# Early-fusion layer: latent keys and values, patch gathers on ScalarE, and a new fixed order of every engine

### Which function is being tuned?

```python
# x: 16 images (3, 96, 96); txt: (16, 77, 256); E = 256, 16 heads of 16, latent 128, INNER = 1024
tok = einsum('bnd,de->bne', patchify(x, 16), W) + b            # 36 patches of 768 numbers each
h = concatenate([cls, tok], 1) + pos
h = layernorm(h) * gamma + beta                                # 37 rows per image
h = concatenate([h, txt], 1)                                   # 114 rows per image
# attention on xn = layernorm(h), causal, over all 114 rows
k_eff = (W_dq.T @ W_uq.T @ W_uk).reshape(16, 16, 128)
v_eff = transpose((W_uv.T @ W_o.T).reshape(128, 16, 16), (1, 0, 2))
c_kv = xn @ W_dkv.T                                            # 128 numbers per token
q = (xn @ W_dq.T @ W_uq.T).reshape(16, 114, 16, 16)
attn = softmax(causal(einsum('bqhl,bkl->bhqk', q . k_eff, c_kv) / sqrt(16)))
h = h + einsum('bhql,hld->bqhd', attn @ c_kv, v_eff)
# feed-forward network: inputs of each product rounded to 8-bit steps per row, weights to -1, 0, 1 times a scale
gate = silu(bitlinear(layernorm(h), w_gate)); up = bitlinear(layernorm(h), w_up)
h = h + bitlinear(gate * up, w_down)
```

### Which lines change?

1. Keys and values: `w_qkv` is replaced by `w_q` and by two factors. A new step `project_lat` makes `latT`, 128 numbers for each token, from `xnT` and the transposed `W_dkv`; keys and values are then one matmul deep from `latT` and `kv_eff`. The fold of `W_dkv` into the weights is gone, and a transpose of it is new.
2. The gather of patches is an ACT copy instead of a GpSimd multiplication by ones.
3. `nmax`, `nmax_p`, `rsum`, `y`, `fx`, `fq`, the statistics and the embedding's small tiles get two buffers, one per image of a pair. Semaphores that counted several steps are split, one per step.
4. The order of each engine's list is new. All engines' calls are written out for the start and the end, and the loop (`i` from 2 to 6) holds the attention of pair `i` and the FFN of pairs `i - 2` and `i - 1`. Rounding of the FFN's input stays on DVE in every pair.
5. Loads: embedding weights first, the query weights behind the rows, `w_down` behind the first three gathered pairs of patches, text of pair 1 by itself on ACT's queue, and one semaphore per FFN matrix.

```diff
-        w_qkv = sb("w_qkv", [P, EK, 3 * E])
+        w_q = sb("w_q", [P, EK, E])
+        dkvT = sb("dkvT", [P, EK, LAT])
...
+        latT = sb("latT", [P, 2 * T])
...
-            sp.dma_start(query[:], w_query).then_inc(ld_query, 16)
+            sp.dma_start(w_emb[:], tok_w.rearrange("(k p) e -> p k e", p=P)).then_inc(ld_emb, 16)
             load_patches(0, ld_pat[0])
-            sp.dma_start(w_emb[:], tok_w.rearrange("(k p) e -> p k e", p=P)).then_inc(ld_emb, 16)
             sp.dma_start(rows[0:FULL], tok_rows[0:FULL]).then_inc(ld_row, 16)
             sp.dma_start(rows[FULL:ROWS], tok_rows[FULL:ROWS]).then_inc(ld_row, 16)
+            sp.dma_start(query[:], w_query).then_inc(ld_query, 16)
...
-                pool.tensor_tensor(pat3[:, t - WHOLE].rearrange("p k (m r) -> p m k r", m=GROUP),
-                                   pat[:, first:first + GROUP, :, x * B_AT:x * B_AT + IMG],
-                                   ones[:, 0:IMG].rearrange("p (m k r) -> p m k r", m=1, k=1)
-                                   .broadcast_to([P, GROUP, PK, IMG]), ALU.mult).then_inc(s_pat, 1)
...
+                act.copy(pat3[:, t - WHOLE].rearrange("p k (m r) -> p m k r", m=GROUP),
+                         pat[:, first:first + GROUP, :, x * B_AT:x * B_AT + IMG]).then_inc(s_pat, 1)
...
+            def evac_lat(i):
+                act.wait_ge(s_lat_ps, i + 1)
+                if i is not 0:
+                    act.wait_ge(s_k_ps, i)
+                    act.wait_ge(s_v_ps, i)
+                act.copy(latT[:], M0[:, 0:2 * T]).then_inc(s_lat, 1)
...
+            def turn_dkv():
+                pe.wait_ge(ld_ident, N_IDENT)
+                pe.wait_ge(ld_attn, N_ATTN)
+                for k in range(EK):
+                    mm = pe.transpose(U_ps[:, k * LAT:(k + 1) * LAT], dkv_sb[:, k * P:(k + 1) * P], ident[:])
+                mm.then_inc(dkvT_ps, 1)
...
+                for k in range(EK):
+                    mm = pe.matmul(M0[:, 0:2 * T], dkvT[:, k], xnT[:, k], start=k == 0, stop=k == EK - 1)
+                mm.then_inc(s_lat_ps, 1)
...
+                    mm = pe.matmul(M1[:, f * 2 * T:(f + 1) * 2 * T], kv_eff[:, f * P:(f + 1) * P], latT[:],
+                                   start=True, stop=True)
...
-                    for k in range(EK):
-                        mm = pe.matmul(M0[0:T, x * E:(x + 1) * E], xnT[:, k, x * T:(x + 1) * T],
-                                       w_qkv[:, k, 2 * E:3 * E], start=k == 0, stop=k == EK - 1)
+                    mm = pe.matmul(M0[0:T, x * E:(x + 1) * E], latT[:, x * T:(x + 1) * T], kv_eff[:, E:2 * E],
+                                   start=True, stop=True)
...
-            for k, ps in enumerate((U_ps, G_ps)):
-                pe.matmul(ps[:], dkv_sb[:, k * P:(k + 1) * P], kv_eff[:], start=True, stop=True).then_inc(wkv_ps, 1)
...
+            with pe.Fori(2, PAIRS - 1) as i:
+                pe.wait_ge(s_fxT, i * 2 - 2)
+                gate(i - 2, 1, 0)
                 scores(i, 0)
...
+                pe.wait_ge(s_hid, i * 4 - 6)
+                up(i - 2, 1, 0)
+                values(i - 1, 1, 1)
+                pe.wait_ge(s_ga, i * 4 - 5)
+                gate(i - 2, 1, 1)
+                pe.wait_ge(s_yT, i * 2)
+                project_v(i)
                 scores_T(i, 0)
+                pe.wait_ge(s_v, i + 1)
                 transpose_max(i, 0)
...
+                pe.wait_ge(s_hid, i * 4 - 5)
+                up(i - 2, 1, 1)
                 add_max(i, 0)
```

More of the change, by code:

```diff
@@ L466, in _ @@
[L466 to L479, removed]
+            embed_root(0)
+            ln1_root(0)
+            embed_root(1)
@@ new lines, in _ @@
+            evac_v(0)
+            evac_q(0)
+            evac_const()
+            round_weights(0, wg_f)
+            gather_patches(3)
+            evac_max(0, 0)
+            gather_patches(4)
+            exp(0, 0, 0)
+            exp(0, 0, 1)
+            round_weights(1, wu_f)
+            evac_yT(0, 0)
+            evac_xnT(1)
+            evac_max(0, 1)
+            evac_q(1)
+            evac_lat(1)
+            gather_patches(5)
+            exp(0, 1, 0)
+            exp(0, 1, 1)
+            evac_k(1)
@@ new lines, in _ @@
+            evac_xnT(7)
+            evac_fxT(5, 0)
+            tanh(5, 0, 0)
+            evac_max(6, 1)
+            exp(6, 1, 0)
+            tanh(5, 0, 1)
+            exp(6, 1, 1)
+            evac_q(7)
+            evac_lat(7)
+            evac_k(7)
+            evac_fxT(5, 1)
+            evac_yT(6, 1)
+            quant(5, 0)
+            tanh(5, 1, 0)
+            evac_max(7, 0)
+            tanh(5, 1, 1)
+            evac_v(7)
+            exp(7, 0, 0)
+            exp(7, 0, 1)
+            evac_hT(5, 0)
@@ new lines, in _ @@
+            quant(5, 1)
+            evac_yT(7, 0)
+            evac_hT(5, 1)
+            evac_fxT(6, 0)
+            tanh(6, 0, 0)
+            tanh(6, 0, 1)
+            evac_max(7, 1)
+            exp(7, 1, 0)
+            evac_fxT(6, 1)
+            exp(7, 1, 1)
+            tanh(6, 1, 0)
+            evac_yT(7, 1)
+            tanh(6, 1, 1)
+            quant(6, 0)
+            evac_fxT(7, 0)
+            evac_hT(6, 0)
+            tanh(7, 0, 0, S_ps[:, 0])
+            quant(6, 1)
+            tanh(7, 0, 1, S_ps[:, 2])
@@ new lines, in _ @@
+            embed_norm(0)
+            ln1_stat(0, 0)
+            ln1_stat(0, 1)
+            ln1_aggr(0)
+            ln1_norm(0, 0)
+            ln1_norm(0, 1)
+            embed_stat(1)
+            ready_halves()
+            sum_abs(2, wd_f)
+            ready_bias3()
+            weight_scales()
+            embed_aggr(1)
+            row_max(0, 0, 0)
+            row_max(0, 0, 1)
+            embed_centre(1)
+            embed_norm(1)
+            ln1_stat(1, 0)
+            ternary(0, wg_f, wg)
@@ new lines, in _ @@
+            ln1_stat(1, 1)
+            ln1_aggr(1)
+            embed_stat(2)
+            embed_aggr(2)
+            ln1_norm(1, 0)
+            ln1_norm(1, 1)
+            row_max(0, 1, 0)
+            row_max(0, 1, 1)
+            attn_sum(0, 0)
+            embed_stat(3)
+            attn_out(0, 0)
+            ln2_stat(0, 0)
+            embed_centre(2)
+            embed_norm(2)
+            ln2_aggr(0, 0)
+            embed_aggr(3)
+            embed_centre(3)
+            embed_norm(3)
@@ new lines, in _ @@
+            ternary(1, wu_f, wu)
+            ln1_stat(2, 0)
+            ln1_stat(2, 1)
+            centre(0, 0)
+            embed_stat(4)
+            input_max(0, 0)
+            embed_aggr(4)
+            ln1_aggr(2)
+            embed_centre(4)
+            row_max(1, 0, 0)
+            row_max(1, 0, 1)
+            input_step(0, 0)
+            ternary(2, wd_f, wd)
+            ln1_norm(2, 0)
+            input_inverse(0, 0)
+            embed_stat(5)
+            input_round(0, 0)
+            embed_norm(4)
@@ new lines, in _ @@
+            attn_sum(6, 1)
+            attn_out(6, 1)
+            up(5, 1, 0)
+            gate(5, 1, 1)
+            input_inverse(6, 0)
+            up(5, 1, 1)
+            hidden_max(5, 1)
+            hidden_step(5, 1)
+            hidden_inverse(5, 1)
+            hidden_scale(5, 1)
+            ln2_stat(6, 1)
+            row_max(7, 1, 0)
+            input_round(6, 0)
+            ln2_aggr(6, 1)
+            centre(6, 1)
+            row_max(7, 1, 1)
+            attn_sum(7, 0)
+            ffn_out(5, 0)
@@ new lines, in _ @@
+            input_max(6, 1)
+            attn_out(7, 0)
+            gate(6, 0, 0)
+            ffn_out(5, 1)
+            input_step(6, 1)
+            ln2_stat(7, 0)
+            input_inverse(6, 1)
+            up(6, 0, 0)
+            gate(6, 0, 1)
+            ln2_aggr(7, 0)
+            input_round(6, 1)
+            centre(7, 0)
+            up(6, 0, 1)
+            hidden_max(6, 0)
+            hidden_step(6, 0)
+            hidden_inverse(6, 0)
+            gate(6, 1, 0)
+            hidden_scale(6, 0)
@@ new lines, in fold_kv, with sum_weights @@
+            def fold_kv():
+                pe.wait_ge(ld_attn, N_ATTN)
+                pe.wait_ge(wq_sb, 1)
+                for k in range(EK):
+                    pe.matmul(G_ps[:, 0:E], uk_sb[:, k], wqT[:, k], start=k == 0, stop=k == EK - 1)
+                for k in range(EK):
+                    mm = pe.matmul(G_ps[:, E:2 * E], uv_sb[:, k], oT_sb[:, k], start=k == 0, stop=k == EK - 1)
+                mm.then_inc(keff_ps, 1)
+            def sum_weights():
+                pe.wait_ge(wabs, 3)
+                pe.matmul(WSUM_PS, ones[:], w_abs[:, 0:3], start=True, stop=True).then_inc(wsum, 1)
@@ L1024, in scores @@
                 mask_chunks(0)
-                if x == 0 and n is not 0:
+                if x == 0:
                     pe.wait_ge(s_k, i * 2 + 2)
+                    pe.wait_ge(s_q, i + 1)
                 for f in range(HALVES):
@@ new lines, in _ @@
+            pe.wait_ge(keff_sb, 1)
+            sum_weights()
+            scores(0, 0)
+            pe.wait_ge(wscale, 1)
```

(181 more changed lines are left out.)

1111 lines of the change are left out of this document (563 added, 548 removed).

### Where does the old version spend its time?

The page is one execution under the profiler, slowest core; times in us unless marked ns, Lnnn a source line. Parts: engine busy times, 40 slices in busy tenths (PEclk is TensorE's granted clock), DMA queues, the critical chain, the costliest instruction groups (busy, mean ns, idle before and its releaser), DMA issues.

```text
span 275.8 us, 7240 instructions
## 1 busy us (share of the span) xinstructions
PE 223.2 (81%) x2795; PEld 165.8 (60%) x2795; DVE 187.3 (68%) x411; ACT 137.9 (50%) x198; POOL 70.8 (26%) x211
## 2 busy tenths in 40 slices
PE   3396784598966999899989989998999899877625
PEld 3164562485744868486767657684776777554415
DVE  0132389614877587877896787878769977777871
ACT  2113743441352275657565664846575566556541
POOL 3011025402441322232323142232323221231300
PEclk9999998769999799999999999999999999999977
DMA  7996610000000010000000000000000000000001
GB/s 222 331 380 203 193 35 0 1 2 12 18 7 17 8 29 2 21 19 0 17 0 17 0 17 0 17 0 17 17 0 17 0 17 2 19 17 4 17 0 35
DMA packets 8835, 11.92 MB, mean 43 GB/s; under 512 B 1396, under 2 KB 6804, under 8 KB 8818
## 3 DMA queue, kind: packets, MB, share of 16 engines
q1 hardware_dynamic: 8225, 11.42, 13.0%
q10 hardware_dynamic: 593, 0.26, 0.4%
HBM read 9.36 MB, written 1.87 MB: 41 GB/s over the span
## 4 chain that ended last, share of the span: by engine, by line
PE 53%; DVE 20%; ACT 15%; issue 5%; DMA 3%; POOL 2%; ACTq 1%; DVEq 0%; POOLq 0%
PE M L977 7%; PE S_ps L1038 5%; PE GU_ps L1126 5%; PE GU_ps L1105 5%; PE GU_ps L1133 5%; ACT prob L540 4%; PE M L994 4%; DVE hs L767 4%; ACT th L555 4%; PE GU_ps L960 3%; DMA ident_h<-consts 3%; DVE hid L761 3%; ACT kT L525 3%; PE GU_ps L1119 3%; PE M L960 3%
## 5 line engine op out<-in xcount | busy, mean ns | idle before, releaser
L704 DVE TENSOR_REDUCE nmax<-S_ps 114x8 f32<-114x912 f32 x32 | 33.9, 1100 | 7.5 <-PE S_ps L1029 7.5
L977 PE MATMUL M<-xnT,w_qkv 128*128 128x228 f32 x120 | 30.6, 405 | 3.0 <-ACT xnT L514 3.0
L555 ACT ACTIVATE th<-GU_ps,xs 114x512 f32<-114x512 f32 x29 | 19.9, 687 | 21.1 <-PE GU_ps L1105 21.1
L977 PEld LDWEIGHTS M<-xnT,w_qkv 128*128 128x128 f32 x120 | 25.2, 217 | 6.1 <-ACT xnT L514 3.4
L540 ACT ACTIVATE prob<-S_ps 114x912 f32<-114x912 f32 x32 | 27.9, 928 | 1.2 <-PE S_ps L1054 1.2
L404 POOL TENSOR_TENSOR h<-h,y 114x256 f32 (+1 forms) x16 | 11.6, 727 | 60.7 <-DVE y L712 60.7
L755 DVE SCALAR_TENSOR_TENSOR ga<-th,GU_ps 114x512 f32<-114x512 f32 x29 | 19.9, 685 | 5.0 <-ACT th L555 4.9
L559 ACT ACTIVATE hq<-hid,hs 114x1024 f32<-114x1024 f32 x16 | 18.4, 1150 | 9.6 <-DVE hs L777 8.9
L1068 PE MATMUL M<-prob,vone 114*32 114x114 f32 x512 | 17.5, 266 | 6.9 <-ACT prob L540 6.3
L761 DVE TENSOR_TENSOR hid<-ga,GU_ps 114x512 f32<-114x512 f32 x29 | 19.9, 688 | 4.3 <-PE GU_ps L1119 2.6
L563 ACT ACTIVATE hT<-GU_ps 128x912 bf16<-128x912 f32 x15 | 14.0, 930 | 14.3 <-PE GU_ps L1126 14.3
(11 more groups left out here) (156 smaller groups left out, 446.4 us busy)
## 6 DMA issues: line engine op xcount, KB each, us to landing
pat<-patches SPq DMA_DIRECT2D x8, 303.0 KB, 8.6
out<-res SPq DMA_DIRECT2D x16, 112.0 KB
h<-txt SPq DMA_DIRECT2D x1, 1078.0 KB
wg_f<-w_gateT SPq DMA_DIRECT2D x1, 1024.0 KB, 11.0
wu_f<-w_upT SPq DMA_DIRECT2D x1, 1024.0 KB, 13.0
wd_f<-w_downT SPq DMA_DIRECT2D x1, 1024.0 KB, 15.4
w_emb<-tok_w SPq DMA_DIRECT2D x1, 768.0 KB, 7.2
attn<-w_attn SPq DMA_DIRECT2D x1, 640.0 KB, 9.1
```

The lines of the kernel that those rows point to most:

```text
L555: act.activation(th[0:T, x, n], banks[n][0][0:T], ACT.Tanh, scale=xs[0:T, x, 2:3]).then_inc(s_th, 1)
L704: dve.tensor_reduce(nmax[0:T, p * 2 * HPB:(p + 1) * 2 * HPB].rearrange("p (j c) -> p j c", j=2), S_ps[0:T, p * 2:p * 2 + 2, 0:HPB * T].rea ...
L977: mm = pe.matmul(bank[:, f * 2 * T:(f + 1) * 2 * T], w_qkv[:, k, s * E + f * P:s * E + (f + 1) * P], xnT[:, k], start=k == 0, stop=k == EK ...
```

### How fast was the old version?

| what | value |
|---|---|
| time, median of 3 | 279.3 us (278.95 to 281.14) |
| profiled execution | 277.63 us, its span 275.8 us |
| TensorE (PE) busy | 223.2 us, 81% |
| VectorE (DVE) busy | 187.3 us, 68% |
| ScalarE (ACT) busy | 137.9 us, 50% |
| GpSimd (POOL) busy | 70.8 us, 26% |
| mean granted clock of TensorE | 0.962 |
| chain that ended last | PE 53%, DVE 20%, ACT 15%, issue 5%, DMA 3% |
| first product of patches begins | 13.30 us, behind the load of the constants (8.63 us) |
| first normalised rows, both images | 0.75 us from 23.03 us |
| write of the token rows of images 4 to 15, first two tiles (DVE `tokn`), x1 in the chain | 3.15 us from 68.47 us |

### What happened to the run time?

Faster: a run takes 8.9% less time than it did.

The changed kernel takes 254.55 us (253.3 to 254.95, four runs) against 279.12 us: a ratio of 0.911, 95% interval 0.908 to 0.915, so 24.6 us or 8.9% less. The profiled execution has a span of 252.5 us, 23.3 us less than the 275.8 us of before.

What follows compares the result with a forecast made beforehand. TensorE sets the pace in the middle, but not alone; no engine is full before or after. Terms 5 + 3.5 + 2 + 11 + 1.5 = 23 us take 279.3 to about 256, some hidden: 257 us, 8 in 10 between 247 and 267.

Steps and rivals of the forecast that it cites:

- The gathers off GpSimd, 5 us: Start: gathers leave GpSimd for ScalarE, about 0.8 us each there; slow VectorE normalisations and token write shrink, removing about 5 us.
- Two matmuls less per pair, 0.9 us of each period: Middle, TensorE: keys and values need two f32 matmuls fewer per pair, worth about 0.9 us; TensorE then needs 22.35 us.
- Less idle time in the middle through double buffers and order, period 23.4 us: Middle: TensorE's idle 1.87 us falls to about 1 us; period 1.7 us less, 11 us over six and a half pairs.
- The start earlier by 3.5 us: Start: product of the first patches no longer waits for constants, starting near 9.5 us, not 13.3 us; 3 to 4 us.
- 1 to 2 us of gain: End: the drain, a chain of VectorE and ScalarE, stays; 1 to 2 us, entered in the sum as 1.5 us.
- A better clock in the start, 2 us: Start: fewer holes should avoid part of the low granted clock on TensorE, about 2 us.
- The way to a slower kernel, 283 us: Fixed engine orders: differing arrivals return holes in every pair, longer drain eats the start's gain; 283 us, slower given 0.03.

### Why was the prediction right, and where its terms were not?

The forecast was 257 us (247 to 267), the measured time 254.55 us. The main cause of the gain is the new order of the lists. With only the gathers moved to ScalarE the old kernel took 273.83 us, 5.2 us less; with the gathers and the latent step in the old order, and the copy of the latent numbers placed well, it took 276.81 us; the whole change takes 254.55 us. What separates the last two, 22 us by their ratios, is the new lists with their loads and second buffers, and without the five larger second buffers the new lists still take 254.11 us. The mechanism of the middle was forecast and was there; that the sum met the time so closely is partly luck. The forecast gave 5.5 us to an earlier first product and a better clock in the start, and by the row maximum of image (1, 0) the changed kernel (68.81 us) is no further than the old one with only the gathers moved (68.75 us). Then pair 1 gained 10.3 us that no term of the forecast held, and the end lost where it was to gain.

- **The gathers off GpSimd, 5 us.** Right in size and in reason. In the kernel before, two normalisations of VectorE took 3.12 us beside a gather of 3.04 us, and 0.7 us once the gather had gone; the gathers alone brought 5.2 us. On ScalarE a gather took 0.76 us, near the 0.8 us that the forecast estimated from its other copies. The two gathers and the two normalisations ended almost together (44.07 and 44.23 us), each of VectorE's instructions taking about as long as one gather. The Trainium skill says, in "SBUF — State Buffer", section "SBUF: two separate sides", that VectorE and GpSimd share a pair of ports as an exclusive lock that is held for a whole instruction; on VectorE's side it names the instructions in a fast mode with two ports and those with two inputs from SBUF. The trace agrees as far as it shows times: 1.6 us for a normalisation that takes 0.4 us alone, beside gathers of 1.52 us each, and 3.15 us for a write of token rows that takes 0.48 us alone, beside two gathers of 2.94 us together.

- **Two matmuls less per pair, 0.9 us of each period.** The forecast took this at full price together with the new order, and there it holds, with 0.7 us instead of 0.9 us. That work has its full price in the new order is shown by the two key matmuls done twice: 0.77 us more busy time, 0.77 us more period, and 5.1 us more for the kernel. What the forecast did not say is that the saving hangs on the order. In the old order the period went from 25.11 to 25.47 us although TensorE was busy 0.43 us less; its wait for the exponentials grew from 0.8 to 1.4 us in a period. In the old lists TensorE reaches the exponentials, `yT` and the normalised rows before they are ready, so less work in front of them becomes more waiting at them. Why the period even grew, by 0.36 us, stays open; ScalarE does 0.3 us more in it.

- **Less idle time in the middle through double buffers and order, period 23.4 us.** The size was nearly right (23.12 us; idle 1.87 to 0.61 us, forecast about 1 us). Of its two reasons the order holds and the larger double buffers do not. With `nmax`, `nmax_p`, `y`, `fx` and `fq` back at one buffer the period is 23.12 us again. The middle brought 9.9 us over five periods, 2.0 us each; 11 us over six and a half, 1.7 us each, were forecast.

- **The start earlier by 3.5 us.** The first product began at 8.05 us instead of 13.30 us, 5.3 us earlier, more than forecast. But it was given back: the first row maximum began at 39.75 us, 8.5 us later than before, and by the row maximum of image (1, 0) nothing of it was left. The term counted what starts the chain and left out what the new lists put into it: the sum of all FFN weights stands ahead of the first scores on TensorE, and the scales ahead of the first row maximum on VectorE, while the down weights landed only at 34.2 us. The forecast named this as a way to lose, and it was there. It cost less than TensorE's 8.6 us of wait: with the down weights loaded earlier VectorE waited 7.96 us for the small loads next in its list, and the kernel took 251.93 us, 2.1 us less by the ratios. With the down weights earlier and the small loads on ScalarE's list it took 251.87 us.

- **The start all the same 14.8 us shorter.** Counted to the row maximum of pair 2, 106.87 us became 92.09 us. With only the gathers moved it was 102.37 us, so 4.5 us are the gathers and 10.3 us the rest, and all of the 10.3 us lie in pair 1: it takes 23.3 us instead of 33.6 us, with TensorE busy 17.3 us instead of 29.3 us. The new lists have embedded the last tiles of patches before pair 1 (7.1 us of TensorE's work that stood in it), with TensorE no busier up to there (47.6 us against 47.7 us), and leave more of the FFN for later; the end is 1.4 us longer than in the kernel before, with 3.8 us more work. That the end would hold so much of it in its holes was not in the forecast, which gave it 1 to 2 us of gain. The latent step and the missing fold did not shorten the start in the old order (the first row maximum began at 35.39 us, with the gathers alone at 31.46 us); what they bring in the new one was not measured.

- **A better clock in the start, 2 us.** The granted clock of the start did not rise (0.94 to 0.93); its lowest stretch moved from 50 to 60 us (0.67, TensorE busy 7.2 us) to 30 to 40 us (0.60, TensorE busy only 3.4 us). Before, 40 matmul records of queries and keys of the start took 491 ns each, where a period of the middle at full clock has 362 ns; after, 80 of the scores took 416 ns, where the middle has 367 ns. By the busy times of the start's groups, priced as in the middle, an estimate is some 4 us lost before and 1 to 2 us after, so the size of the term fits, but no run has it by itself.

- **The way to a slower kernel, 283 us.** It did not come: the middle keeps only 0.61 us idle. That the price of a badly placed entry is real was shown by chance. With the copy of the latent numbers two places later in ScalarE's list, behind a tanh, the old kernel with gathers and latent step took 284.8 us instead of 276.81 us, 1.35 us in each period.

Open: lists, loads, small second buffers and split semaphores were not exchanged one by one, so how much each of them has in the 10.3 us of pair 1 and the 9.9 us of the middle is not shown; for the middle the five larger buffers are excluded.

### What carries over to other kernels?

- Before work is counted as saved on the busiest engine, look at what ends its waits in one period: if it waits for other engines, less work can become more waiting, and the gain then comes only with a new order. The test is to put the work in twice in the final order and see whether the period grows by the same amount (here 0.77 us for 0.77 us).
- A wait for a load in a fixed list is a loss only up to the next late load in that list; read all landings of the start together before moving one.
- A second buffer that the order does not use costs space and brings nothing: taking five back changed the time by less than its spread.
- Read landmarks of the program (here the row maxima) in both traces against each other: an earlier first product told nothing, and the row maxima of pairs 1 and 2 told where the start gained.

### What did the runs show of the hardware?

A load can hold an issuing list for long while large transfers are under way, and it need not be a large one: four loads of rows, 74 KB and less each, held SyncE's list 14.2 us, and the last of them held ScalarE's list 13.76 us when they were issued there, ahead of its first copy. The size of the load does not decide it here: when 924 KB of text was SyncE's next load there, it stood 13.25 us, and in the kernel before, three loads of patches 9.64 us. The same 1 MB load landed 17.0 us after issue with the small loads behind it on SyncE's list, and 26.0 us after issue with these on ScalarE's list and the text behind it. The Trainium skill says, in "DMA: Bandwidth & Descriptors", section "Issuing engines are not separate DMA queues", that transfers of all issuing engines run on the same 16 DMA engines, and that issuing from several engines saves only the time that the sequencer takes to initiate a DMA, usually small beside the transfer. The first half agrees with these runs: issued 14 us earlier, with the small loads on the other list, the down weights landed at 33.0 us instead of 34.2 us. The second half, that this time is small, did not hold here: a single issue kept a list for 13.76 us.
